# A vision tower with sixteen experts on one core: the gate and up products of the fixed expert steps, computed with the weights as the stationary side

### What is the reference?

```
logits = x2d @ w_router;  probs = softmax(logits);  vals, idx = top_k(probs, 2)
vals = vals / sum(vals)
for e in range(16):
    gate, up = split(x2d @ w_gate_up[e], 2)      # 192 -> 384 and 384
    h = silu(gate) * up
    out = out + combine[:, e] * (h @ w_down[e])  # 384 -> 192
```

### Which lines change?

In the fixed steps the weights become the stationary side of the gate and up products and the tokens stream. The 384 channels of gate and of up come out on the partitions, in three blocks of 128 each, and each block has a bank of its own (gate: 0, 1, 3; up: 2, 4, 7), 128 columns wide. `silu` and `gated` work on blocks, and `gated` writes `hT` directly: h has the channels on its partitions already, so `h_turn`, its copy `copy_h` and the buffer `hh` fall away in the fixed steps. `hT` exists twice, for even and odd steps. TensorE now waits, before the gate and up products of step j, until the three blocks of h of step j-1 are in `hT`, since these products write over the banks that `silu` and `gated` read. The listed steps keep the old form (`gate_and_up_wide`, `silu_wide`, `gated_wide`). ScalarE's and VectorE's loops are written out: the fixed steps plainly, the listed ones each under its own condition. The diff:

```diff
@@ -243,7 +243,7 @@
         xT = under(3 * 128)
         sg = under(FF)
         hh = under(FF)
-        hT = under(FF)
+        hT = [under(FF) for _ in range(2)]
         entry = under(STEPS * 3)
         at = [0]
         flat_h = hsum[:, :, :].rearrange("p t n -> p (t n)")[:, 0:FLAT]
@@ -344,8 +344,16 @@
         entry_in = [known_in[n] for n, (a, b) in enumerate(KNOWN) for _ in range(a, b)] + extra_in
         gathered = sem("gathered")
         xtr_done, xT_ready = sem("xtr_done"), sem("xT_ready")
-        gate_done, up_done, sg_ready, hh_ready = sem("gate_done"), sem("up_done"), sem("sg_ready"), sem("hh_ready")
-        htr_done, hT_ready, y_done, y_ready = sem("htr_done"), sem("hT_ready"), sem("y_done"), sem("y_ready")
+        gate_done, up_done, sg_ready, hT_ready = sem("gate_done"), sem("up_done"), sem("sg_ready"), sem("hT_ready")
+        hh_ready, htr_done = sem("hh_ready"), sem("htr_done")
+        y_done, y_ready = sem("y_done"), sem("y_ready")
+        NF = FF // 128
+
+        def parts_of(j):
+
+            return NF * min(j, E) + max(j - E, 0)
+
+        gate_banks, up_banks = [ps[n] for n in (0, 1, 3)], [ps[n] for n in (2, 4, 7)]
         zeros_out = sem("zeros_out")
         y_out, flat_in = sem("y_out"), sem("flat_in")
         piece_in = [sem(f"piece_in{n}") for n in range(PIECES)]
@@ -812,30 +820,32 @@
                 last.then_inc(xT_ready, 1)
 
             def silu(j):
-                act.wait_ge(gate_done, j + 1)
+                for c in range(NF):
+                    act.wait_ge(gate_done, j * NF + (c + 1))
+                    act.activation(sg[:, 128 * c:128 * c + 128], gate_banks[c][:, 0:128], ACT.Silu).then_inc(sg_ready, 1)
+
+            def silu_wide(j):
+                act.wait_ge(gate_done, parts_of(j + 1))
                 act.activation(sg, ps[0][:, 0:FF], ACT.Silu).then_inc(sg_ready, 1)
 
             def copy_h(j):
-                act.wait_ge(htr_done, j + 1)
-                act.activation(hT, ps[4][:, 0:FF], ACT.Copy).then_inc(hT_ready, 1)
-
-            def step(j):
-                copy_h(j - 1)
+                act.wait_ge(htr_done, j - E + 1)
+                act.activation(hT[j % 2], ps[4][:, 0:FF], ACT.Copy).then_inc(hT_ready, 1)
+
+            act.wait_ge(x_zeros, 1)
+            copy_x(0)
+            for j in range(E):
                 silu(j)
                 copy_x(j + 1)
-
-            act.wait_ge(x_zeros, 1)
-            copy_x(0)
-            silu(0)
-            copy_x(1)
-            step(1)
-            with act.Fori(2, SLOT_TILES + 1) as j:
-
-                with act.If(j <= used):
-                    with act.If(j < used):
-                        step(j)
-                    with act.If(j == used):
+            for j in range(E, STEPS + 1):
+                with act.If(used >= j):
+                    if j > E:
                         copy_h(j - 1)
+                    if j < STEPS:
+                        with act.If(used > j):
+                            silu_wide(j)
+                            if j + 1 < STEPS:
+                                copy_x(j + 1)
 
             act.wait_ge(y_out, used * 16)
             for n in range(PIECES):
@@ -1117,26 +1127,35 @@
             used = tiles_used(dve)
 
             def gated(j):
-                dve.wait_ge(up_done, j + 1)
-                dve.wait_ge(sg_ready, j + 1)
+                if j >= 2:
+
+                    dve.wait_ge(y_done, j - 1)
+                for c in range(NF):
+                    dve.wait_ge(up_done, j * NF + (c + 1))
+                    dve.wait_ge(sg_ready, j * NF + (c + 1))
+                    dve.tensor_tensor(hT[j % 2][:, 128 * c:128 * c + 128], up_banks[c][:, 0:128],
+                                      sg[:, 128 * c:128 * c + 128], ALU.mult).then_inc(hT_ready, 1)
+
+            def gated_wide(j):
+                dve.wait_ge(up_done, parts_of(j + 1))
+                dve.wait_ge(sg_ready, parts_of(j + 1))
                 dve.tensor_tensor(hh, ps[2][:, 0:FF], sg, ALU.mult).then_inc(hh_ready, 1)
 
             def scaled_y(j):
                 dve.wait_ge(y_done, j + 1)
-                dve.tensor_scalar(xy[:, bass.ds(j * D, D)], ps[5][:, 0:D], entry[:, bass.ds(j * 3, 1)], None,
+                dve.tensor_scalar(xy[:, j * D:j * D + D], ps[5][:, 0:D], entry[:, j * 3:j * 3 + 1], None,
                                   ALU.mult).then_inc(y_ready, 1)
 
             gated(0)
-            gated(1)
-            scaled_y(0)
-            with dve.Fori(2, SLOT_TILES + 1) as j:
-
-                with dve.If(j <= used):
-                    with dve.If(j < used):
-                        gated(j)
-                        scaled_y(j - 1)
-                    with dve.If(j == used):
-                        scaled_y(j - 1)
+            for j in range(1, E):
+                gated(j)
+                scaled_y(j - 1)
+            for j in range(E, STEPS + 1):
+                with dve.If(used >= j):
+                    if j < STEPS:
+                        with dve.If(used > j):
+                            gated_wide(j)
+                    scaled_y(j - 1)
 
             dve.wait_ge(flat_in, 16)
             for n in range(PIECES):
@@ -1413,36 +1432,41 @@
             def expert(n):
                 return pe.value_load(ei[0:1, n:n + 1], min_val=0, max_val=E - 1)
 
-            def gate_and_up(j, e):
-                if j < E:
-                    a = GU0 + (E - 1 - j) * 3 * FF
+            def gate_and_up(j):
+                banks = (gate_banks, up_banks)
+                a = GU0 + (E - 1 - j) * 3 * FF
+                for c in range(NF):
                     for half in range(2):
                         rows = slice(64 * half, 64 * half + 64)
-                        mm(ps[2 * half][:, 0:FF], xT[rows, 128 + 128 * half:256 + 128 * half],
-                           big[rows, a + 2 * FF:a + 3 * FF], start=True, stop=False, tile_position=(64 * half, 0))
-                    for half, done in enumerate((gate_done, up_done)):
-                        mm(ps[2 * half][:, 0:FF], xT[:, 0:128], big[:, a + FF * half:a + FF * half + FF],
-                           start=False, stop=True).then_inc(done, 1)
-                else:
-                    for half, done in enumerate((gate_done, up_done)):
-                        mm(ps[2 * half][:, 0:FF], xT[:, 128 + 128 * half:256 + 128 * half],
-                           big[:, bass.ds(e * (3 * FF) + (GU0 + 2 * FF), FF)], start=True, stop=False)
-                        mm(ps[2 * half][:, 0:FF], xT[:, 0:128], big[:, bass.ds(e * (3 * FF) + (GU0 + FF * half), FF)],
-                           start=False, stop=True).then_inc(done, 1)
+                        mm(banks[half][c][:, 0:128], big[rows, a + 2 * FF + 128 * c:a + 2 * FF + 128 * c + 128],
+                           xT[rows, 128 + 128 * half:256 + 128 * half],
+                           start=True, stop=False, tile_position=(64 * half, 0))
+                for half, done in enumerate((gate_done, up_done)):
+                    for c in range(NF):
+                        b = a + FF * half + 128 * c
+                        mm(banks[half][c][:, 0:128], big[:, b:b + 128], xT[:, 0:128], start=False, stop=True)\
+                            .then_inc(done, 1)
+
+            def gate_and_up_wide(e):
+                for half, done in enumerate((gate_done, up_done)):
+                    mm(ps[2 * half][:, 0:FF], xT[:, 128 + 128 * half:256 + 128 * half],
+                       big[:, bass.ds(e * (3 * FF) + (GU0 + 2 * FF), FF)], start=True, stop=False)
+                    mm(ps[2 * half][:, 0:FF], xT[:, 0:128], big[:, bass.ds(e * (3 * FF) + (GU0 + FF * half), FF)],
+                       start=False, stop=True).then_inc(done, 1)
 
             def h_turn(j):
-                pe.wait_ge(hh_ready, j + 1)
-                for k in range(3):
+                pe.wait_ge(hh_ready, j - E + 1)
+                for k in range(NF):
                     last = pe.transpose(ps[4][:, 128 * k:128 * k + 128], hh[:, 128 * k:128 * k + 128], eye)
                 last.then_inc(htr_done, 1)
 
             def down(j, e):
-                pe.wait_ge(hT_ready, j + 1)
+                pe.wait_ge(hT_ready, parts_of(j + 1))
                 if j:
                     pe.wait_ge(y_ready, j)
-                for k in range(3):
+                for k in range(NF):
                     w = big[:, j * 3 * D + D * k:j * 3 * D + D * k + D] if j < E else big[:, bass.ds(e * (3 * D) + D * k, D)]
-                    last = mm(ps[5][:, 0:D], hT[:, 128 * k:128 * k + 128], w, start=(k == 0), stop=(k == 2))
+                    last = mm(ps[5][:, 0:D], hT[j % 2][:, 128 * k:128 * k + 128], w, start=(k == 0), stop=(k == NF - 1))
                 last.then_inc(y_done, 1)
 
             def step(j):
@@ -1451,10 +1475,16 @@
                     pe.wait_ge(late_in[j - (E - LATE)], 32)
                 up_e = expert(j - E + LISTED) if j >= E else None
                 down_e = expert(j - 1 - E) if j > E else None
-                if j:
```

(12 more changed lines are left out.)

### What did one profiled run look like?

One profiled execution on the slowest core, in us unless ns is written; L12 is line 12 of the kernel. 1 busy time (PEld: TensorE's weight loads), 2 busy tenths in 40 slices (PEclk: granted clock), 3 DMA queues, 4 the chain that ended last, 5 costly groups with the idle time before them and its releaser, 6 DMA issues.

```text
span 307.1 us, 5145 instructions
## 1 busy us (share of the span) xinstructions
PE 252.3 (82%) x1787; PEld 208.4 (68%) x1787; DVE 134.9 (44%) x347; ACT 103.8 (34%) x280; POOL 119.2 (39%) x130
## 2 busy tenths in 40 slices
PE   0999999889898897998999896504899999999910
PEld 0898788778597686887999686504566666667710
DVE  0063654767834587446567914640022222222114
ACT  0804942315713046424003611100444444444300
POOL 6033003295021693022890076173231555666220
PEclk9999999999999999999999997955999999999985
DMA  7503894005000040000000001692246442222026
GB/s 289 208 0 105 312 407 183 1 2 205 0 2 23 0 169 38 0 24 1 2 0 2 1 1 30 161 369 34 41 114 228 160 164 89 64 64 79 28 70 211
DMA packets 15661, 29.79 MB, mean 97 GB/s; under 512 B 6068, under 2 KB 10276, under 8 KB 15380
## 3 DMA queue, kind: packets, MB, share of 16 engines
q1 hardware_dynamic: 10948, 20.43, 19.5%
q10 hardware_dynamic: 2304, 5.16, 4.7%
q0 software_dynamic: 2384, 3.86, 4.1%
HBM read 25.36 MB, written 4.09 MB: 96 GB/s over the span
## 4 chain that ended last, share of the span: by engine, by line
PE 49%; DVE 17%; POOL 14%; issue 9%; DMA 5%; ACT 4%; POOLq 0%; ACTq 0%; SPq 0%; DVEq 0%
PE bank L1424 7%; PE bank L1307 5%; PE bank L1445 4%; PE bank L1421 4%; POOL slots L612 4%; PE bank L1171 4%; POOL experts L587 4%; PE bank L1181 4%; PE bank L1324 3%; PE bank L1370 3%; POOL rstd_a L529 2%; POOL parts L633 2%; DVE experts L870 2%; DMA front<-fw 2%; PE bank L1160 2%
## 5 line engine op out<-in xcount | busy, mean ns | idle before, releaser
L1171 PE MATMUL bank<-constants 128*128 128x96 f32 x246 | 33.1, 296 | 14.5 <-DMA slots<-slot_contents,slot_index 14.5
L1171 PEld LDWEIGHTS bank<-constants 128*128 128x128 f32 x246 | 32.1, 211 | 14.9 <-DMA slots<-slot_contents,slot_index 14.7
L1122 DVE TENSOR_TENSOR probs_by_key<-bank,probs_by_key 128x384 f32<-128x384 f32 x19 | 10.6, 557 | 55.2 <-PE bank L1424 48.5
L627 POOL DMA_INDIRECT front<-moe_in,probs_by_key x20 | 19.1, 957 | 34.5 <-DMA front<-moe_in,probs_by_key 30.5
L1307 PE MATMUL bank<-experts,front 96*96 96x208 f32 x160 | 29.3, 339 | 1.3 <-DVE experts L977 1.3
L1307 PEld LDWEIGHTS bank<-experts,front 96*96 96x96 f32 x160 | 25.9, 163 | 3.9 <-DVE experts L977 2.0
L587 POOL TENSOR_TENSOR experts<-experts 96x416 f32<-96x416 f32 x20 | 23.4, 1188 | 8.9 <-DVE experts L977 8.9
L977 DVE TENSOR_TENSOR experts<-bank,constants 96x416 f32<-96x416 f32 x40 | 21.3, 582 | 12.3 <-POOL experts L587 9.3
L612 POOL DMA_INDIRECT slots<-slot_contents,slot_index x16 | 15.8, 987 | 26.3 <-DVE slot_index L1082 22.2
L1424 PE MATMUL bank<-experts,probs_by_key 128*128 128x384 f32 x64 | 24.9, 512 | 0.0
L633 POOL DMA_INDIRECT parts<-front,probs_by_key x19 | 18.6, 980 | 13.8 <-DVE front L1126 9.8
(11 more groups left out here) (186 smaller groups left out, 478.2 us busy)
## 6 DMA issues: line engine op xcount, KB each, us to landing
experts<-wgu SPq DMA_DIRECT2D x6, 768.0 KB, 5.7
patches<-xp SPq DMA_DIRECT2D x6, 384.0 KB, 5.1
experts<-wdn SPq DMA_DIRECT2D x1, 2304.0 KB, 13.2
experts<-wgu ACTq DMA_DIRECT2D x4, 576.0 KB, 7.5
experts<-wgu SPq DMA_DIRECT2D x4, 576.0 KB, 4.2
front<-fw SPq DMA_DIRECT2D x1, 1840.0 KB, 7.2
experts<-wdn ACTq DMA_DIRECT2D x4, 288.0 KB, 5.7
experts<-wdn SPq DMA_DIRECT2D x4, 288.0 KB, 3.1
```

The lines of the kernel that those rows point to most:

```text
L627: pool.indirect_dma_start(xy[:, j * D:j * D + D], None, moe_in, bass.IndirectOffsetOnAxis(entry[:, j * 3 + 1:j * 3 + 2].bitcast(I32), 0)). ...
L1171: mm(bank[:, 0:96], eye, eye[:, 0:96], start=True, stop=True)
```

### What were the times without the change?

| | us |
|---|---|
| median of three executions | 309.94 |
| the profiled execution | 309.0 |
| its span, first to last instruction | 307.1 |
| mean granted TensorE clock (1 is full) | 0.95 |

### Did it help?

Run time went down by 0.59%.

| | median us | lowest to highest | executions |
|---|---|---|---|
| before | 309.14 | 308.75 to 311.18 | 20 |
| after | 307.90 | 306.98 to 309.62 | 20 |

The ratio is 0.9941, 95% interval 0.9924 to 0.9958: 1.2 us less between the medians, 1.8 by the ratio. The profiled execution has a span of 305.8 us.

The account below looks back on a forecast made before the run. TensorE bounds the kernel, with gathers nearly late: 1.64 us less by tile 16 plus 0.33 in step 16 makes 1.97, so 309.94 becomes 307.9 us, range 305.8 to 311.5.

Parts of the forecast that it names:

- A pass of 128 columns, 0.111: TensorE, gate and up products: an fp32 pass of 128 columns with new weights takes 0.111 us.
- The partial overlap: Rival, 4%: weight loads and columns overlap only in part everywhere, a pass takes 0.155 us, the kernel 317.9 us.
- The step, 3.60: TensorE's fixed step: 3.86 - 0.33 (turn of h) + 0.02 (row-tiled) + 0.05 (full products) = 3.60 us.
- The slow rival: Rival, 12%: row tiles take turns at their weight loads, 0.66 us more a step, 4.26, the kernel 315.9 us.
- The gathers hold TensorE: Turns of x at tiles 6, 8, 10 wait for gathers; the first ten steps' gain is lost, all but 0.1 us.
- Gathers at the same times as before: Sign of being right: gathers keep their times, since gathers and late weights release one another without TensorE.
- Tile 0 to 16: TensorE's fixed steps: the turn of tile 16 comes at 276.25 against 277.89, 1.64 us earlier.
- Step 16 without the turn of h, 0.33: Between tiles 16 and 17, otherwise wide form: 4.10 us becomes 3.77, 0.33 less.
- Scatters: GpSimd, tail: tile 15's scatter goes at 283.0, tiles 16 to 18 are not held; the end moves the full 1.97 us.
- at most a few tenths either way: Written-out loops and untaken conditions after step 19, beside DMA waits at the end: nothing, at most a few tenths.

Follow-up runs that it names:

- e5: e2 with the row-tiled products issued three of gate, then three of up, instead of in gate/up pairs; 310.75 us, ratio to before 1.0027.
- e2: Changed kernel with late expert weights sent for at 8, 10, 12, 14 landed gathers instead of 4, 6, 8, 10; 305.78 us, ratio to before 0.9900.
- e3: Kernel before the change with late expert weights sent for at 8, 10, 12, 14 landed gathers; 308.82 us, ratio to before 0.9996.
- e7: As e2, but late weights sent for at 6, 8, 10, 12 landed gathers; 305.64 us, ratio to before 0.9881.
- e6: e2 with one more 16-column ScalarE copy ahead of the copies to xT in steps 1 to 15; 305.84 us, ratio to before 0.9891.

### Why was the prediction right?

It said 307.9 from a median of 309.94; the median after is 307.90, and the one before settled at 309.14 over more executions. That the time was met to the last digit is luck: the base was 0.8 too high and the gain too large by nearly as much. The direction and the mechanism were right, and the size, 2.0 predicted, was 1.2 between medians, 1.8 by the ratio and 1.71 in the traces from tile 0 to 17. By its steps:

- A pass of 128 columns, 0.111: measured 0.111. No row of before had that shape; the 96-column fillers and the proportion of the columns stood on both sides of it. The partial overlap that the Trainium skill gives ("TensorE: Matmul & The Clock Gate", "Back-to-back issue gap"), 0.155 in the prediction (0.109 x 81 / 56 is 0.158), was not there.
- The step, 3.60: measured 3.60, its terms 0.87 and 1.44 as summed. The slow rival (row tiles taking turns at their loads) is out for pairs. e5 shows that it would be partly true in another order, 0.32 of the 0.66.
- The gathers hold TensorE: right as a sum, not place by place. Predicted were waits of 1.0, 0.3 to 0.5 and 0.4 us at tiles 6, 8 and 10 (by its own terms tile 8 had 0.6: held until 239.29, tile 6 is followed by tile 8 at 246.49, against a landing that allows 247.09; the sum to tile 16 goes by the landing at tile 10 and isn't touched); turn to turn, measured against 3.60, the kernel after lost 0.30, 0.28 and 1.14 at tiles 6, 7 and 8, and 0.29 between tiles 8 and 11. From tile 2 to 16 that makes 276.74 - 224.33 - 14 x 3.60 = 2.0, which is also the predicted sum (276.25 - 223.93 - 50.40 = 1.9). Only the latest landing counts, since each wait takes from the next. "Gathers at the same times as before" held for gather 10 within 0.2 us, and not for gathers 6 to 8; that the sum came out in spite of these is in part luck. e2, e3 and e7 show the cause.
- Tile 0 to 16: 61.13 before, 59.55 after, 1.58 less; predicted 1.64.
- Step 16 without the turn of h, 0.33: this was mis-sized. Tiles 16 and 17 are 3.97 apart, not 3.77: 0.13 was gained. The first wide product began 278.03 - 276.96 = 1.07 after the first pass of `down`, where the six passes take 0.98, and its weight load of 0.11, which had been hidden under the turn of h, stood in the open. These two are the 0.20 that was missed. What held the load until 278.02 stays open. It is 0.15 after xT was ready (277.87), but in e6 a load came 0.08 after xT. It is also 0.08 after the last pass of `down` had its columns through (276.96 + 0.98 = 277.94), about as long as the drain ahead of the row tiles, though no row tiles follow here. The profile calls the wait "issue", and no run took it apart. TensorE's passes, ScalarE's copies and the load:

```profile
276.96 1.14 PE L1469 MATMUL bank<-experts,probs_by_key 128*128 128x192 f32 x6
278.03 0.91 PE L1452 MATMUL bank<-experts,probs_by_key 128*128 x2
...
277.16 0.28 ACT L816 ACTIVATE probs_by_key<-bank 128x128 f32<-128x128 f32 x1 [0.61 <-PE bank L1430]
277.33 0.54 ACT L818 ACTIVATE probs_by_key<-bank 64x128 f32<-64x128 f32 x2
...
278.02 0.19 PEld L1452 LDWEIGHTS bank<-experts,probs_by_key 128*128 128x128 f32 x1 [0.22 <-issue]
```

- Scatters: right. Those of tiles 14 and 15 went back to back, and tile 16's waited for y. From the turn of tile 0 to the last scatter it is 78.00 before and 76.06 now, 1.94 less, as the 1.97 predicted; but 0.23 of this is the earlier start of VectorE's product, which the prediction had at nothing ("at most a few tenths either way"), and makes up for what step 16 missed. The scatters of tiles 15 and 16 of the kernel after:

```profile
283.15 0.96 POOL L641 DMA_INDIRECT parts<-front,probs_by_key  x1 [0.30 <-issue]
286.91 0.96 POOL L641 DMA_INDIRECT parts<-front,probs_by_key  x1 [2.80 <-DVE front L1146]
```

### What carries over to other kernels?

When an engine's step gets shorter, look up what arrives at a pace of its own and by how much it is early now. Here the gathers' lead was nothing at tiles 6 and 8, and half of the steps' gain (2.0 of 16 x 0.26 = 4.2 us) turned into waits until a transfer elsewhere was moved by one constant. A transfer beside a paced chain belongs where the lead is large, not where it is free to start. And which operand is stationary can be chosen so that a product comes out in the form its consumer needs: with passes of 128 columns this cost 0.07 us a step and saved a turn of 0.33.

### What did the runs show of the hardware?

- fp32 passes of 128 columns with new 128x128 weights each run 0.111 us apart at a granted clock of 1.00 (12 of them in 1.44 us, less a first load of 0.11): load and columns of equal length hide each other.
- Twelve passes in two row tiles take 0.87 us when neighbours in the queue are on different rows (kernel after), 1.19 when six of one tile come first (e5).
- A weight load followed ScalarE's last copy to xT after 0.08 us in e6.
- While 864 KB of weights came in, an indirect gather of 96 KB took 4.7 us from its start to that of the next (234.54 to 239.24 in the kernel after), against 2.8 without them (231.26 to 234.02 in e2).
